# A bidirectional LSTM inside a mixture of experts: the input part of two steps at once, as rounded products over 128 weight columns

## The diff under test

The x part is computed for two successive steps at once: a "fill" has 128 weight columns (two steps of 64 rows) of one direction and 512 of the 1024 output columns, in a PSUM bank of its own (banks 4 to 7). x and Wi are each split into a rounded value (fp32r) and its rest, and three rounded products (hi x hi, hi x lo, lo x hi) take the place of one float32 product. VectorE "moves" the rows of a step from there into the bank of the step, adding the bias; the seeds are gone. Of the recurrent part, i and f are one group of products of 512 columns, g and o one of 256 each, signalled separately. One fill stands ahead of the turn of h and one behind. The turned h goes into the bank of i and f, which VectorE clears first. Step 0 has no recurrent part. ScalarE, GpSimd and VectorE split Wi in the last slots of the attention (and use `vbd` and the encoder's weights' place for it, so that GpSimd clears `vbd` for each expert and the next encoder's weights are loaded after the first fill), GpSimd splits x. The loops over the steps are unrolled, and the load of the LSTM's weights is four transfers. ScalarE waits for g and o apart.

```diff
+        (gate, _, hT), _ = carve(hidden, 0, 4 * DF, 4 * P, DF)
...
+        wi_hi = [v.rearrange("p (k n) -> p k n", k=2) for v in (enc_sb[:, 0:2 * 4 * DF], vbd[:, :])]
...
-                sp.wait_ge(proj_kept, e * ALL_KEPT + 1)
+                sp.wait_ge(filled, e * FILLS + 1)
                 sp.dma_start(enc_sb[:, :], encw[e]).then_inc(enc_in, 16)
...
-                sp.dma_start(lstm_sb[:, :], lstmw[e]).then_inc(lstm_in, 16)
+                for d in (0, 1):
+                    of = slice(2 * d * 8 * DF, (2 * d + 1) * 8 * DF)
+                    sp.dma_start(lstm_sb[:, of], lstmw[e, :, of]).then_inc(wi_in[d], 16)
+                for d in (0, 1):
+                    of = slice((2 * d + 1) * 8 * DF, (2 * d + 2) * 8 * DF)
+                    sp.dma_start(lstm_sb[:, of], lstmw[e, :, of]).then_inc(lstm_in, 16)
                 sp.dma_start(bias[:, :], lstmb[e]).then_inc(lstmb_in, 16)
+                for d in (0, 1):
+                    sp.dma_start(bias_swapped[64 * (1 - d):64 * (2 - d), :],
+                                 lstmb[e, 64 * d:64 * d + 64, :]).then_inc(lstmb_in, 16)
...
-
-                    pe.wait_ge(x_turned, e * T + t + 1)
-                    pe.wait_ge(seeded, e * SEEDS + t + 1)
-                    for half in (0, 1):
-                        for k in (0, 1):
-                            for d in (0, 1):
-                                last = mm(ps[64 * d:64 * d + 64, 2 * par + half, :], xs4[:, par, k, 64 * d:64 * d + 64],
-                                          wl[:, 2 * d, k, half * 512:half * 512 + 512], False, False,
-                                          skip_group_check=True)
...
-                    last.then_inc(z_in, 1)
-
-                def step(t, par, last_step=False):
-                    pe.wait_ge(h_kept, e * (T + 1) + t + 1)
-                    for half in (0, 1):
-                        for k in (0, 1):
-                            for d in (0, 1):
-                                last = mm(ps[64 * d:64 * d + 64, 2 * par + half, :], hT2[:, k, 64 * d:64 * d + 64],
-                                          wl[:, 2 * d + 1, k, half * 512:half * 512 + 512], False, k == 1,
-                                          skip_group_check=True)
-                        last.then_inc(z_lo if half == 0 else z_hi, 1)
-
-                    def turn_h():
...
-                                turned = mm(ps[64 * h:64 * h + 64, 4, k * P:(k + 1) * P], hstep[:, at:at + 64], ident)
-                        turned.then_inc(h_turned, 1)
...
-                    if last_step:
-                        turn_h()
+                def fill(p, half, d):
+
+                    if half == 0:
+                        pe.wait_ge(x_turned, e * (2 * STEP_PAIRS) + (2 * p + d + 1))
+                    if p:
+                        pe.wait_ge(moved[half], e * T + 2 * p)
+                    held(pe)
+                    n = slice(half * 512, half * 512 + 512)
+                    o = ps[:, 4 + 2 * half + d, :]
+                    for k in (0, 1):
+                        hi, lo = (rounded(xs6[:, p % 2, l, d, k, :]) for l in (0, 1))
+                        w_hi_, w_lo_ = rounded(wi_hi[d][:, k, n]), rounded(wl[:, 2 * d, k, n])
+                        mm(o, hi, w_hi_, k == 0, False)
+                        mm(o, hi, w_lo_, False, False)
+                        last = mm(o, lo, w_hi_, False, k == 1)
+                    last.then_inc(filled, 1)
...
+                def z_of(t, at, w):
+                    if at < 2 * DF:
+                        return ps[:, t % 2, at:at + w]
+                    return ps[:, at // DF, t % 2 * DF:t % 2 * DF + w]
+
+                def recur(t, signal, at, w):
+
+                    for k in (0, 1):
+                        for d in (0, 1):
+                            last = mm(z_of(t, at, w)[64 * d:64 * d + 64], hT2[:, k, 64 * d:64 * d + 64], wl[:, 2 * d + 1, k, at:at + w], False, k == 1,
+                                      skip_group_check=True)
+                    last.then_inc(signal, 1)
+
+                def turn_h(t):
+                    pe.wait_ge(h_new, e * T + t + 1)
+                    for k in (0, 1):
+                        for h in (0, 1):
+                            at = k * P + 64 * h
+                            turned = mm(ps[64 * h:64 * h + 64, t % 2, k * P:(k + 1) * P], hstep[:, at:at + 64], ident,
+                                        False, k == 1, skip_group_check=True)
+                    turned.then_inc(h_turned, 1)
...
+                pe.wait_ge(wi_rest, e * 3 + 3)
+                pe.wait_ge(wi_last, e + 1)
+                for half in (0, 1):
+                    for d in (0, 1):
+                        fill(0, half, d)
+                pe.wait_ge(lstm_in, e * 32 + 32)
+                for t in range(T):
+                    if t == 0:
+                        pe.wait_ge(moved[0], e * T + 1)
+                        pe.sem_inc(z_if, 1)
+                        pe.wait_ge(moved[1], e * T + 1)
+                        pe.sem_inc(z_g, 1)
+                        pe.sem_inc(z_o, 1)
...
                     else:
-
-
-                        input_part(t + 1, 1 - par, turn_h)
-
-                input_part(0, 0)
-                with pe.Fori(0, T // 2) as i:
-                    step(i * 2, 0)
-                    step(i * 2 + 1, 1)
-                step(T - 1, 0, last_step=True)
...
+                        pe.wait_ge(moved[0], e * T + t + 1)
+                        pe.wait_ge(h_kept, e * T + t)
+                        recur(t, z_if, 0, 2 * DF)
+                        pe.wait_ge(moved[1], e * T + t + 1)
+                        held(pe)
+                        recur(t, z_g, 2 * DF, DF)
+                        recur(t, z_o, 3 * DF, DF)
+                    if t < T - 1:
+                        fill(t // 2 + 1, t % 2, 0)
+                    turn_h(t)
+                    if t < T - 1:
+                        fill(t // 2 + 1, t % 2, 1)
...
+                dve.wait_ge(v_zeroed, e + 1)
...
-                def seed(par):
-                    V.tensor_copy(ps[:, 2 * par:2 * par + 2, :],
-                                  bias[:, :].rearrange("p (h n) -> p h n", h=2)).then_inc(seeded, 1)
-
...
+                last_d, last_k = ROUND_SLOT[SCORE_SLOTS - 1]
+                dve.wait_ge(wi_rounded, e * 4 + 4)
+                V.tensor_tensor(rounded(wl[:, 2 * last_d, last_k, :]), wl[:, 2 * last_d, last_k, :],
+                                rounded(wi_hi[last_d][:, last_k, :]), ALU.subtract).then_inc(wi_last, 1)
+                keep_pair(SCORE_SLOTS - 1)
+
+                def move(t, half):
+
+                    odd = t % 2
+                    for d in (0, 1):
+                        dve.wait_ge(filled, e * FILLS + (4 * (t // 2) + 2 * half + d + 2))
+                        there, here = (slice(64 * r, 64 * r + 64) for r in (d ^ odd, d))
+                        z = ps[here, 2:4, odd * DF:odd * DF + DF] if half else ps[here, odd, :].rearrange(
+                            "p (g n) -> p g n", g=2)
+                        x, b = (v.rearrange("p (g n) -> p g n", g=2) for v in (
+                            ps[there, 4 + 2 * half + d, :],
+                            (bias_swapped if odd else bias)[there, half * 512:half * 512 + 512]))
+                        last = V.tensor_tensor(z, x, b, ALU.add)
+                    last.then_inc(moved[half], 1)
+
+                dve.wait_ge(lstmb_in, e * 48 + 48)
                 dve.wait_ge(z_bits, e + 1)
...
+                move(0, 0)
+                move(0, 1)
+                move(1, 0)
+
+                def lstm_step(t, split):
+                    k = e * T
+
+                    dve.wait_ge(gates, k * 3 + (3 * t + 1))
                     V.tensor_tensor(cell[:, :], cell[:, :], gate[:, DF:2 * DF], ALU.mult).then_inc(c_new, 1)
-                    dve.wait_ge(gates, k * 3 + 2)
+                    V.memset(ps[:, t % 2, 0:DF], 0.0)
...
                     V.tensor_tensor(gate[:, 0:DF], gate[:, 0:DF], gate[:, 2 * DF:3 * DF], ALU.mult).then_inc(ig_new, 1)
...
-                    dve.wait_ge(ig_new, k + 1)
+                    dve.wait_ge(c_new, k * 2 + (2 * t + 1))
+                    dve.wait_ge(ig_new, k + (t + 1))
                     V.tensor_tensor(cell[:, :], cell[:, :], gate[:, 0:DF], ALU.add).then_inc(c_new, 1)
...
-                    dve.wait_ge(c_tanh, k + 1)
-                    dve.wait_ge(gates, k * 3 + 3)
...
-                    dve.wait_ge(h_saved, k * 2 + 1)
-                    V.tensor_copy(hT, ps[:, 4, 0:DF]).then_inc(h_kept, 1)
-                    if not last:
-
-                        seed(par)
+                    dve.wait_ge(h_turned, k + (t + 1))
+
+                    dve.wait_ge(h_saved, k * 2 + (2 * t + 1))
+                    V.tensor_copy(hT, ps[:, t % 2, 0:DF]).then_inc(h_kept, 1)
+                    if t + 1 < T:
+                        move(t + 1, 1)
+                    if t + 2 < T:
+                        dve.wait_ge(h_kept, k + (t + 1))
```

(189 more changed lines are left out.)

10 lines of the change are left out of this document (3 added, 7 removed).

## The program it belongs to

```python
def _lstm_dir(x, Wi, Wh, b):                    # x (64, 49, 256), Wi and Wh (256, 1024)
    h0 = jnp.zeros((x.shape[0], Wh.shape[0]), x.dtype)
    def step(carry, xt):
        h, c = carry
        zg = xt @ Wi + h @ Wh + b
        i, f, g, o = jnp.split(zg, 4, axis=-1)
        c = jax.nn.sigmoid(f) * c + jax.nn.sigmoid(i) * jnp.tanh(g)
        h = jax.nn.sigmoid(o) * jnp.tanh(c)
        return ((h, c), h)
    _, hs = lax.scan(step, (h0, h0), jnp.swapaxes(x, 0, 1))
    return jnp.swapaxes(hs, 0, 1)
...
h = o @ aow + aob                               # output of the attention
hf = _lstm_dir(h, wif, whf, bf)
hb = _lstm_dir(h[:, ::-1], wibk, whbk, bbk)[:, ::-1]
mem = jnp.concatenate([hf, hb], axis=-1)
```

## The kernel as it stood

| what | value |
|---|---|
| median of 3 runs | 3270.99 us (3261.45 to 3272.66) |
| the profiled execution: time, span | 3275.8 us, 3274.0 us |
| busy share: PE, VectorE, ScalarE, GpSimd | 92%, 55%, 44%, 20% |
| chain that ended last: PE, VectorE, ScalarE | 78%, 12%, 6% |
| PE busy in the float32 products of the LSTM, 128x512 | 1379.3 us in 6272 records |
| PE busy, VectorE busy, granted clock, 600 to 700 us | 100.00 us, 46.16 us, 1.00 |

### Profiler output for the unedited kernel

The page is one execution under the profiler, slowest core; times in us unless marked ns, Lnnn a source line. Parts: engine busy times, 40 slices in busy tenths (PEclk is TensorE's granted clock), DMA queues, the critical chain, the costliest instruction groups (busy, mean ns, idle before and its releaser), DMA issues.

```text
span 3274.0 us, 61093 instructions
## 1 busy us (share of the span) xinstructions
PE 3014.7 (92%) x23224; PEld 1778.6 (54%) x23224; DVE 1797.4 (55%) x2819; ACT 1452.0 (44%) x2792; POOL 655.0 (20%) x1069
## 2 busy tenths in 40 slices
PE   8638989999998989999999899999999899999996
PEld 4225763333795763333696673333597674333496
DVE  3673954444365964444355883444455684444455
ACT  2536752222466662222356662222356773222354
POOL 0011531111101541111100451111200452111100
PEclk9759999999999999999999999999999999999998
DMA  3000020000000011000000011000000011000000
GB/s 145 0 0 1 3 102 0 0 0 0 1 1 1 3 61 41 0 0 0 1 1 1 2 60 43 0 0 0 1 1 1 2 41 45 0 0 0 0 1 20
DMA packets 6878, 47.41 MB, mean 14 GB/s; under 512 B 672, under 2 KB 1320, under 8 KB 5032
## 3 DMA queue, kind: packets, MB, share of 16 engines
q1 hardware_dynamic: 6696, 44.83, 3.5%
HBM read 43.23 MB, written 1.61 MB: 14 GB/s over the span
## 4 chain that ended last, share of the span: by engine, by line
PE 78%; DVE 12%; ACT 6%; issue 4%; DMA 0%; POOL 0%; SPq 0%; ACTq 0%; DVEq 0%; POOLq 0%
PE ps L402 76%; DVE memory L949 2%; DVE memory L951 2%; PE ps L617 2%; DVE memory L960 2%; DVE memory L774 1%; ACT memory L1258 1%; ACT memory L1268 1%; ACT dec_sb L1241 0%; ACT memory L1241 0%; DVE lstm_sb L779 0%; DVE memory L962 0%; DVE memory L942 0%; DVE lstm_sb L926 0%; ACT L1110 0%
## 5 line engine op out<-in xcount | busy, mean ns | idle before, releaser
L402 PE MATMUL ps<-lstm_sb,hidden 128*64 128x512 f32 x6272 | 1379.3, 592 | 6.7 <-POOL hidden L1457 6.7
L402 PEld LDWEIGHTS ps<-lstm_sb,hidden 128*64 128x64 f32 x6272 | 443.7, 137 | 792.5 <-issue 682.1
L1305 ACT ACTIVATE hidden<-ps 128x512 f32<-128x512 f32 x196 | 117.0, 597 | 723.0 <-PE ps L402 714.8
L1451 POOL COPY memory<-hidden 128x128 f32 (+1 forms) x196 | 80.3, 410 | 1204.5 <-DVE hidden L1016 1204.5
L1003 DVE TENSOR_TENSOR cell<-cell,hidden 128x256 f32<-128x256 f32 x196 | 83.5, 426 | 330.2 <-ACT hidden L1305 330.2
L1435 POOL TENSOR_TENSOR memory<-memory 128x784 f32<-128x784 f32 x128 | 194.8, 1522 | 268.0 <-DVE memory L962 268.0
L990 DVE COPY ps<-bias 128x1024 f32<-128x1024 f32 x200 | 243.3, 1218 | 3.8 <-PE ps L402 3.8
L402 PE MATMUL ps<-lstm_sb_rounded,hidden_rounded 128*128 128x392 f32 x768 | 231.2, 349 | 2.2 <-ACT memory L1110 2.2
L1005 DVE TENSOR_TENSOR hidden<-hidden 128x256 f32<-128x256 f32 x196 | 83.4, 425 | 210.3 <-ACT hidden L1307 210.3
L402 PE MATMUL ps<-mixed_rounded,hidden_rounded 128*128 128x392 f32 x576 | 177.1, 373 | 22.6 <-DVE memory_rounded L1043 17.6
L402 PE MATMUL ps<-lstm_sb_rounded,dec_sb_rounded 128*128 128x392 f32 x544 | 187.5, 345 | 0.0
(11 more groups left out here) (270 smaller groups left out, 5031.8 us busy)
## 6 DMA issues: line engine op xcount, KB each, us to landing
lstm_sb<-in_lstmw SPq DMA_DIRECT2D x4, 4096.0 KB, 13.7
dec_sb<-in_decw SPq DMA_DIRECT2D x4, 1926.5 KB, 7.1
memory<-in_patches SPq DMA_DIRECT2D x4, 1568.0 KB, 15.0
enc_sb<-in_encw SPq DMA_DIRECT2D x4, 1416.0 KB, 10.5
mixed<-in_patches SPq DMA_DIRECT2D x4, 784.0 KB, 15.6
bias<-in_lstmb SPq DMA_DIRECT2D x4, 512.0 KB, 14.4
out<-acc SPq DMA_DIRECT2D x1, 1568.0 KB, 5.1
lstm_sb<-in_tokw SPq DMA_DIRECT2D x1, 676.5 KB
```

Of the source, the lines that this page charges most:

```text
L402: return pe.matmul(o, l, r, start=start, stop=stop, **kw)
L1305: A(gate[:, 0:2 * DF], ps[:, 2 * par, :], ACT.Sigmoid).then_inc(gates, 1)
```

## On the chip

The edit cost 1.4% of the run time.

The changed kernel takes 3310.7 us (median of 4 runs, 3304.4 to 3313.3) against 3267.15 us before (4 runs): ratio 1.0135, 95% interval 1.0117 to 1.0154. It is 43.5 us slower; the forecast was 72 us less.

What follows compares the result with a forecast made beforehand. TensorE, busy without a gap, was taken to bound the LSTM at 7.35 us a step; a new cycle of 6.92 saves 0.43 x 196 = 84 us, so 3271 - 84 + 12 = 3199 us, between 3165 and 3245.

Steps and rivals of the forecast that it cites:

- the loop of dependences: LSTM step, one turn of h to the next: almost as long as TensorE's 7.35 us before, 6.92 us after.
- the term of 1.29 us for the second fill: Between turn of h and recurrent part: six rounded products of 512 columns, estimated at 0.215 us each, 1.29 us a fill.
- the forecast's sum for a step: New LSTM step: 2.57 recurrent part + 0.22 to the tanh + 2.35 + 0.49 turn + 1.29 second fill = 6.92 us.
- Its other terms: Rest of the LSTM step: recurrent part up to g 2.57 us, 0.22 to the tanh's start, 2.35 after, turn 0.49.
- waiting 0.4 us for h: TensorE in the new LSTM step: it was to wait about 0.4 us for h inside the 6.92 us.
- The moves of VectorE: LSTM step: four moves hold up the cell update, 7.5 us a step, about 3312 us; slower had chance 0.07.
- The costs once per expert: Around each LSTM: rounding input weights in attention, first turn of x, four fills in series; some 3 us each, 12 in all.

## Review

### Why the prediction was wrong

The prediction had the changed kernel at 3199 us (3165 to 3245) and gave slower a chance of 0.07; it took 3310.7, against 3267.15 before.

- **The main cause.** The changed kernel puts products over 128 weight columns between products over 64 in every step, and TensorE loses time at each change of the array's shape. With fills of float32 products, equal in columns and waits, the kernel took 3306 us when they came in 64-column pieces and 3414 us when they covered 128 columns; a step took 7.42 and 8.00 us, for four changes of shape. Two of the changes stand around the second fill (the one behind the turn of h), in the loop of dependences, and cost 0.35 us there. With the turn of h over 128 columns as well, which takes away the change between turn and second fill, the recurrent part started 0.15 us earlier and the kernel took 3292 us. The Trainium skill, "TensorEngine Tiling (Array Packing)", Key Properties, says that changing the tiling mode "drains the TensorE". These runs agree; the page gives no price.
- **The step that failed** is the term of 1.29 us for the second fill, in the forecast's sum for a step (turn of h, second fill, recurrent part up to g, gates: 6.92 us). It took 1.73: from the turn of h to the first gate the trace has 4.16 us where the terms gave 3.72. Of the 0.44, 0.35 are the two changes of shape, and 0.09 the six products, which load every 0.23 us and not every 0.215. The rate had been read from rows in which products of one shape follow each other, and nothing was charged for entering and leaving them. The attention of the kernel before has both kinds of change in its trace, with 0.17 and 0.39 us of issue ahead of the weight loads; it couldn't give the price by itself, since 0.29 us of issue stand between products of one shape as well.
- **The loop was the right one.** Its other terms held, but for 0.07 us: the gates took 2.42 us in place of 2.35, with VectorE's clearing of the bank ahead of the product with g. So 0.44 + 0.07 are the 0.52 us between 6.92 and the 7.44 measured, or 100 us over 192 steps, of the 112 that the forecast is off. Halving the second fill shortened turn to first gate by 0.70 us; with g signalled only after o the kernel took 3451 us, 8.23 a step. The early g thus pays 0.79 us a step, and the second fill, where only a quarter of the x part (0.86 us) stood before, takes slightly more back: 7.44 against 7.35.
- **Neither limit of a step came down.** The kernel before took 7.35 us a step with TensorE full (0.49 turn, 3.43 recurrent part, 3.43 x part), and its loop of dependences, added up from the same terms, was as long (0.49 + 0.86 + 3.43 + 0.22 + 2.35 = 7.35). After the change the loop is 7.44. TensorE's own work, as an estimate from the measured terms, is 0.49 + 3.43 + 2.76 for two fills + 0.66 for four changes of shape = 7.34: the changes of shape use up the 0.67 us of x part that were saved. The forecast had it at 6.50, waiting 0.4 us for h.
- **The moves of VectorE**, the reason given for a slower time (3312 us), are not what made it so; that this number is nearly the measured one is chance. The moves took 0.70 us as estimated and in the changed kernel end before the first product of the cell can start. They are the next limit: with half the second fill the step was 7.05 us where the loop alone would give 6.75. Without the changes of shape the forecast's 6.92 would thus hardly have been reached; no run shows it.
- **The costs once per expert**, set at 12 us over the four experts, were about 20 by the traces. The second and ninth steps of each LSTM weren't foreseen at all: 8 us for second steps, which in three experts ran at a granted clock of 0.56 to 0.58 after TensorE had been busy for 2.1 to 2.3 of 5 us, and 6 for ninth steps, in which ScalarE waits for a centring that now comes behind four moves (1.4 us each). Another 6 us lie between one LSTM and the next, where the forecast had named the rounding of Wi in the attention, the turn of x and the first fills. The lower clock can account for them: the first fills took 7.35 us, the first 4.5 us of them at a clock of 0.62, and the same products took 5.79 us at 1.00 in two experts of the kernel with the turn over 128 columns, 1.56 us less for each of four. 46 steps of 4 experts at 0.09 are 17, plus 20, about the 36 us between the profiled spans (3274.0 and 3310.2). The medians are 43.5 us apart; the other 7 us are within the spread of runs (3261 to 3276 us before, 3304 to 3313 after).

### What to carry to other kernels

In a loop of dependences, price a replaced block of products from its neighbours' last load to the next one's first, with the changes of array shape at both ends, and not by its products alone: here two changes cost a quarter of what the block's products took. Do the same sum for the engine's own work: what is saved in columns can be used up by the changes. Work that only fills TensorE's time should stand where the engine waits anyway; cutting its columns is worth nothing if more of it moves between the result of one step and the start of the next. When a step's limit moves from one engine's throughput to the loop, look for the engine that ends just in time (here VectorE, by 0.2 us), as it took about half of the further gains tried here.

### What the runs showed of the hardware

- A change between 64- and 128-column products cost 0.15 to 0.18 us: 0.35 for the two around the second fill, and about 0.66 for four in a step that TensorE's own work sets (8.00 us against 7.34 of products). It did so with float32 on both sides. A change of type without one of shape (a float32 turn over 128 columns, then an fp32r fill) left no gap.
- An fp32r product of 128 weight columns and 512 columns went every 0.23 us; in the attention of the kernel before, six loads of products with 392 columns took 1.01 us. Two float32 products of 128 weight columns and 512 columns took 1.71 us.
- Short stretches of little work were at times followed by the lower clock: TensorE was busy for 2.14 us in 5, then had a granted clock of 0.56 over 7 us, and 2.6 us were lost. It hit second steps in three of four experts in the profiled run, and in one of four with the turn over 128 columns. In the other expert TensorE was busy for 2.12 us in 5, and the clock stayed at 1.00; what decides it stays open.
